# A 416-byte spacer in front of the shared weights of the second stage

### Which function is being tuned?

```python
x = x + layernorm(gated_scan(layernorm(x)))   # first stage: 8192 rows of 512
x = x + layernorm(ffn(layernorm(x)))          # second stage
# ffn, with xf of 8192 x 512:
shared = silu(xf @ sw1 + sb1) * (xf @ sw3 + sb3) @ sw2 + sb2     # hidden width 1024
for k in range(2):                                               # two of eight experts per row, by row number
    h = gelu(xs @ w1 + b1); y = h @ w2 + b2                      # hidden width 512
out = (shared + (y_0 + y_1) / 2) / 2
```

### What was edited?

A tensor that nothing reads or writes, of 104 floats (416 bytes) in each partition, is declared ahead of `sw1_hi`. All tensors of the second stage declared behind it (`sw1`, `sw3`, `sw2`, `w2`, `hid`, the bias rows) move up by 416 bytes; `xt`, `w1` and all that the first stage uses stay. By the declared sizes, with small tensors rounded up to 32 bytes, the tensors of `Shared` end 1632 bytes beyond a multiple of 2048 bytes (counted from where they begin), and all of the second stage's large tensors are whole multiples of 2048 bytes. No instruction is added or removed.

```diff
@@ phase_b
+        sb("same_offset", [P, 104])
         sw1_hi, sw1_lo = sb("sw1_hi", [P, KC, HS], F32R), sb("sw1_lo", [P, KC, HS], F32R)
         sw3_hi, sw3_lo = sb("sw3_hi", [P, KC, HS], F32R), sb("sw3_lo", [P, KC, HS], F32R)
         sw2_hi, sw2_lo = sb("sw2_hi", [P, HS // P, D], F32R), sb("sw2_lo", [P, HS // P, D], F32R)
```

### What does the profiler show before the change?

How to read it: one execution, slowest core, us unless ns; L and a number is a source line. 1 busy time by engine, 2 the same in 40 slices (tenths; PEclk the granted TensorE clock), 3 DMA queues, 4 the chain that set the end, 5 groups by cost and what they waited for, 6 DMA issues and landing times.

```text
span 3026.9 us, 32067 instructions
## 1 busy us (share of the span) xinstructions
PE 2830.1 (93%) x11136; PEld 2074.9 (69%) x11136; DVE 1594.3 (53%) x2365; ACT 1231.6 (41%) x1858; POOL 306.1 (10%) x553
## 2 busy tenths in 40 slices
PE   5898989888999977999999999999999999999998
PEld 4455555455555534888888887888887888888886
DVE  4999999999999996323123223123123223123122
ACT  6666667666666653323133122133132133133122
POOL 0111111111111111001001001001001001001000
PEclk8899999999999988999999999999999999999999
DMA  3011111111111013110010010010010010010000
GB/s 119 14 42 42 56 56 56 42 42 42 42 42 42 28 56 125 57 53 32 1 53 32 1 52 23 12 49 26 10 49 21 16 49 17 19 47 15 24 15 14
DMA packets 57897, 115.79 MB, mean 38 GB/s; under 512 B 3946, under 2 KB 4080, under 8 KB 57492
## 3 DMA queue, kind: packets, MB, share of 16 engines
q1 hardware_dynamic: 57748, 113.96, 10.9%
HBM read 80.40 MB, written 33.55 MB: 38 GB/s over the span
## 4 chain that ended last, share of the span: by engine, by line
PE 60%; issue 0%; POOL 0%; ACT 0%; DVE 0%; POOLq 0%; DVEq 0%; ACTq 0%
PE psum L1150 12%; PE psum L1152 12%; PE psum L1151 12%; PE psum L1204 8%; PE psum L1203 8%; PE psum L1202 8%; PE psum L1144 1%; PE psum L1201 1%; POOL y_sc L1097 0%; POOL y_sc L1099 0%; DVE y_bn L1390 0%; DVE hid_lo L1373 0%; ACT psum L1312 0%; ACT psum L1273 0%; ACT hid_hi L1290 0%
## 5 line engine op out<-in xcount | busy, mean ns | idle before, releaser
L1373 DVE TENSOR_TENSOR hid_lo<-psum,hid_hi 128x512 fp32r<-128x512 f32 x256 | 177.2, 692 | 577.5 <-ACT hid_hi L1290 577.5
L470 PE MATMUL psum<-wout,h 128*128 128x512 f32 x1024 | 476.1, 620 | 0.0
L1366 DVE SCALAR_TENSOR_TENSOR psum<-psum,b_s,xn 128x512 f32<-128x512 f32 x128 | 97.1, 759 | 707.8 <-PE psum L1152 707.8
L1150 PE MATMUL psum<-xt_hi,sw_hi 128*128 128x512 f32 x1024 | 406.1, 397 | 0.0
L1151 PE MATMUL psum<-xt_lo,sw_hi 128*128 128x512 f32 x1024 | 405.6, 396 | 0.0
L1152 PE MATMUL psum<-xt_hi,sw_lo 128*128 128x512 f32 x1024 | 405.4, 396 | 0.0
L470 PEld LDWEIGHTS psum<-wout,h 128*128 128x128 f32 x1024 | 205.8, 201 | 242.3 <-issue 239.0
L1290 ACT ACTIVATE hid_hi<-psum 128x512 fp32r<-128x512 f32 x256 | 153.4, 599 | 383.4 <-DVE psum L1366 372.6
L453 PE MATMUL psum<-xt_hi,w_hi 128*128 128x512 f32 x512 | 234.0, 457 | 51.3 <-ACT xh L550 33.8
L1264 ACT ACTIVATE xn<-psum,b_s 128x512 f32<-128x512 f32 x128 | 88.3, 690 | 424.8 <-PE psum L1152 424.6
L1152 PEld LDWEIGHTS psum<-xt_hi,sw_lo 128*128 128x128 f32 x1024 | 193.0, 188 | 47.0
(11 more groups left out here) (147 smaller groups left out, 4792.0 us busy)
## 6 DMA issues: line engine op xcount, KB each, us to landing
rows<-in_x SPq DMA_DIRECT2D x32, 1024.0 KB, 5.3
stage<-in_w SPq DMA_DIRECT2D x72, 256.0 KB, 3.2
x_rows<-rows SPq DMA_DIRECT2D x16, 1024.0 KB, 4.3
rows<-x_rows SPq DMA_DIRECT2D x16, 1024.0 KB, 5.5
out_rows<-rows SPq DMA_DIRECT2D x16, 1024.0 KB, 4.2
stage<-in_sw SPq DMA_DIRECT2D x24, 256.0 KB, 3.6
h<-in_w_in SPq DMA_DIRECT2D x1, 2048.0 KB, 10.0
wout<-in_w_out SPq DMA_DIRECT2D x1, 2048.0 KB, 12.3
```

Source lines behind the costliest of these rows:

```text
L470: mm = pe.matmul(bank, h[:, k // KC, k % KC, j * P:(j + 1) * P], wout[:, k], start=False, stop=(k == HC - 1))
L1150: pe.matmul(bank, w_hi[:, kc, at], xt_hi[:, kc], start=(kc == 0), stop=False)
L1373: dve.tensor_tensor(hid_lo[:, k % 2], bank, hid_hi[:, k % 2].bitcast(F32), ALU.subtract).then_inc(hid_lo_done, 1)
```

### What were the times without the change?

| | value |
|---|---|
| median time | 3026.93 us |
| profiled execution, its own time | 3028.82 us |
| profiled execution, span | 3026.9 us |
| TensorE matmul busy | 2830.1 us (93%) |
| VectorE, ScalarE, GpSimd busy | 53%, 41%, 10% |
| mean granted TensorE clock | 0.971 |
| matmuls of `sw1`, `sw3` with the rows (L1150, L1151, L1152) | 3 x 1024, means 397, 396 and 396 ns |
| matmuls of `w1` with the rows (the same lines) | 3 x 512, means 395, 392 and 393 ns |
| matmuls of `sw2` with the activations (L1202, L1203, L1204) | 3 x 512, mean 390 ns each |
| matmuls of `w2` with the activations (the same lines) | 3 x 512, means 397, 393 and 395 ns |

### What happened to the run time?

Run time went down by 1.1%.

The kernel with the spacer takes 2994.57 us (median of four runs, 2993.69 to 2994.86), the kernel before takes 3026.39 us (four runs, 3025.29 to 3028.31). The ratio is 0.9894, with a 95% interval of 0.9882 to 0.9906: 1.06% or 31.8 us less. The profiled execution has a span of 2992.5 us against 3026.9 us; that is 34.4 us less and not 31.8, mainly because the profiled execution of the kernel before took 3028.82 us, 2.4 us above its median.

What follows compares the result with a forecast made beforehand. The prediction took TensorE alone to bound the second stage. 3072 matmuls of `sw1` and `sw3` at 3.8 ns less each gave 11.5 us, so 3026.9 - 11.5 = 3015.4 us, with a range of 3004 to 3029 us.

Steps and rivals of the forecast that it cites:

- TensorE sets the pace of the second stage: Second stage: TensorE alone was said to bound it, busy 397.68 of 400 us, so gains per matmul shorten the whole.
- the relation of `sw1` and `sw3` to the rows: Second stage: the only address relation said to change, from 1632 bytes apart modulo 2048 to zero.
- the size of one term: 3072 matmuls of `sw1` and `sw3` with the rows: 3.8 ns less each, 11.5 us in all.
- a gain of 19 us at the step of `sw2`: `sw1` and `sw3` matmuls: if they reached 227.5 ns, 6.3 ns less each, the time would be about 3008 us.
- a term put at nothing: `w1`, `w2` and `sw2` matmuls: operand relations unchanged, so no gain was counted for them.
- the address could not be the whole cause: Second stage: three pairs all at zero modulo 2048 differed by 4 ns in step, so something else was said to matter.
- The relation itself: Second stage: operands of `sw1` and `sw3` with the rows were said to lie at zero modulo 2048 after the change.
- The slower side: 1536 `sw2` matmuls: if quick only by place, 4.2 ns more each, 3033 us without other gains; slower by over 0.2%: 0.12.

### Why was the prediction wrong?

**What was right.** TensorE sets the pace of the second stage (busy for 397.8 of 400 us after the change), and what a matmul gains from start to start is gained at the end: between the two profiled executions the steps of the second stage became 33.3 us shorter in sum, its length 33.4 us. The change also works through the relation of `sw1` and `sw3` to the rows, as forecast, and it is faster.

**The main cause.** The stationary operand of a matmul (the slice that is loaded into TensorE) and the moving operand (what is streamed past it) now agree modulo 256 bytes everywhere in the second stage, and so TensorE starts a matmul every 226.7 ns in all four products. This time from start to start is called the step here. Before, the 3072 matmuls of `sw1` and `sw3` with the rows, whose addresses differed by 416 bytes, had a step of 234.0 ns; that is 22.6 us of the gain. The other 10.7 us came from `w1`, `w2` and `sw2`. That it is the relation and nothing else of the change is shown by moving every tensor another 32 bytes, which left the time at 2994.35 us; by a spacer of 32 bytes, with a distance of 384 bytes, which left the step at 233 ns and the time at 3017.7 us; and by a distance of 256 bytes, which gave 2993.3 us.

**The step that failed: the size of one term.** The prediction took the 230.0 ns of the `w1` block as what `sw1` and `sw3` would reach, 3.8 ns less than they had (3.75 before rounding), 11.5 us in all. But 230.0 ns was the mean of a block of 12 matmuls that was slow at its start (nine steps at 231 ns) and had settled at 226.7 ns at its end. The settled step was the one to carry over: 3072 times (234.0 - 226.7) ns is 22.4 us. The prediction named a gain of 19 us at the step of `sw2` as a possibility and did not make it the likeliest case; its 227.5 ns for that step, also a mean over a block, had the same fault in small.

**The step that was missing: a term put at nothing.** The prediction argued that `w2` and `sw2` with the activations keep their relation and that `w1` always agreed with the rows, so it gave them no gain; and from their unlike steps it argued that the address could not be the whole cause. Both fail for one reason: what is disturbed is also the passage from one block of matmuls to the next, when the next block's operands lie at another address modulo 256. With `sw1` and `sw3` put at the rows' address and the other weights and activations 32 bytes away, the operands of each product agreed, and the kernel took 3008.44 us, 14 us more than with all at one address; its blocks began with some five steps of 232 ns. Before the change the blocks of `w1` and of `w2` followed each other at two addresses and began with slow steps of the same kind; with the blocks of `sw2`, which began so too, they lost 10.7 us to this, a third of the gain.

**The relation itself** was also taken too strictly. The prediction had the operands at zero modulo 2048 after the change, and that holds only for the beginnings of the tensors: the slices read by one matmul are multiples of 512 bytes apart there, and with the tensors 256 bytes apart the time was 2993.3 us. The change works because 0 agrees modulo 256 as well.

**The slower side.** That `sw2` was quick because of where it lay did not come about; it went from 350.4 to 348.2 us.

**What is behind the relation** was not isolated further. The timeline of the kernel before has the weight load of the next matmul beside the running one:

```profile
2052.33 0.19 PEld L1151 LDWEIGHTS psum<-xt_lo,sw_hi 128*128 128x128 f32 x1
2052.56 0.39 PE L1151 MATMUL psum<-xt_lo,sw_hi 128*128 128x512 f32 x1
```

The load starts at 2052.33 us, as the matmul before its own starts, and runs for 0.19 of the 0.23 us until the next start, so during most of each step TensorE reads both operands. Beside the last matmul of a block the load is already that of the next block (at 2057.71 us, of the activations for `sw2`). That fits a disturbance at a passage, but only one step of a passage has this mixture, and the slow steps behind it are more. The Trainium skill, "TensorE: Matmul & The Clock Gate", section "Step-by-step: what each phase is for", says: "Loading the next tile's weights doesn't steal SBUF read bandwidth from the running matmul." For operands that agree modulo 256 nothing here speaks against it. For those that don't, the step grew from 226.7 to 234.0 ns while weights were being loaded, and the measurement decides what such a step costs; no run shows whether the load is what lengthens it. That the two reads meet in some part of the memory is an argument from this overlap, not something a run showed. Why a passage takes some nine steps to settle at one distance and one to three at another stays open too.

### What carries over to other kernels?

Where TensorE runs without waits, read the step from start to start by pair of operands, and inside a block as well as over it: a mean over a block mixes a settled step with a disturbed start. If the step differs between products of one shape, look at the addresses of the stationary and the moving operands, and lay all operands that TensorE reads in one stage out so that they agree modulo 256; 160 bytes of padding did as much here as 416. Aligning one product alone leaves the cost of the passages: with `sw1` and `sw3` aligned and the rest 32 bytes away, 14 of the 32 us were missing. All of this was measured with one kind of matmul, 128x128 by 512 on values of type `F32R` with a weight load before each; other types and shapes were not run.

### What was not expected of the hardware?

- The settled step of such a matmul depends on the distance of its two operands in SBUF: 226.7 ns with tensors that begin 0, 256 and 512 bytes apart (modulo 2048), 233.0 ns at 384 and 234.0 ns at 416 bytes, at a granted clock of 1.00. Where both lie together does not matter: 32 bytes further, the step was the same.
- A passage between blocks at different addresses disturbs the matmuls behind it: five steps of 232 ns at a distance of 32 bytes, nine of 231 ns in the `w1` block at 416 bytes. At 256 and 512 bytes it does not.
- The weight loads of `sw1` and `sw3` show nothing of it, 187 to 188 ns before and after; it is the matmul's record that grows, from 389 ns to 392 to 400 ns.
